# Two-layer decoder with routed experts: the first feed-forward's expert rows go to eight planes instead of three accumulating buffers

## Chip, cores and metric

The kernel runs on one core of one Trainium2 chip. The metric is device time in microseconds (us); lower is better. The time of a kernel is the median of several runs. Instruction times come from one profiled execution, recorded by the hardware profiler, and are counted from its first instruction.

## The reference, cut to what matters

Two decoder layers in sequence, each with self-attention, cross-attention against a context of 77 tokens, and a feed-forward of one shared and eight routed experts. There are 4 batches of 512 tokens, model width 128, expert width 512. Everything is float32. The change is about the first feed-forward, in which each expert has its own list of tokens, chosen as the 4,096 largest of all 8 x 2,048 gate values, so that a token can be with any number of experts from none to eight:

```python
def _L0_ffn_ref(x, gate_weight, W1, b1, W2, b2, Ws1, bs1, Ws2, bs2):
    xf = x.reshape(-1, Dd)
    S = xf.shape[0]
    scores = jax.nn.softmax(xf @ gate_weight.T, axis=-1).T
    vals, idx = jax.lax.top_k(scores.reshape(-1), S * CAPACITY)      # CAPACITY = 2
    gate = jnp.zeros((Ee, S), x.dtype).at[idx // S, idx % S].add(vals)
    h = jax.nn.gelu(jnp.einsum('sd,edf->esf', xf, W1) + b1[:, None, :], approximate=True)
    y = jnp.einsum('esf,efd->esd', h, W2) + b2[:, None, :]
    out = jnp.einsum('es,esd->sd', gate, y)
    return (out + gelu(xf @ Ws1 + bs1) @ Ws2 + bs2).reshape(Bb, s, Dd)
x = x + _L0_ffn_ref(_layernorm(x, axis=-1), ...)
x = x + _L1_attn_ref(_layernorm(x, axis=-1), ...)
```

The second feed-forward differs in one thing that matters here: each token has exactly two experts.

## The kernel before

One program with hand-written semaphores. `plan()` writes one list of steps, and every engine walks this list and issues its part of each step, so the order in the list is the order on each engine. The steps run through six phases: SELF0, CROSS0, FFN0, SELF1, CROSS1, FFN1.

**The feed-forward.** TensorE works in routed tiles of 128 token slots; there are 39 (`TILES`), each with one expert. For a tile, GpSimd gathers the token rows from memory by an indirect DMA (`gather`, L1078), TensorE transposes a pair of tiles (L1725), step `rup` multiplies by the first weight and adds the bias (L1740, L1428 to L1430: three float16 products for a float32 one), ScalarE applies gelu, step `rdown` multiplies by the second weight, and ScalarE scales the result by the gate into one of eight row buffers (L1393, `ry`, in the memory of `rope`). GpSimd then scatters the 128 rows back to memory by another indirect DMA (L1196 in FFN0, L1199 in FFN1). The gather of tile i + 12 stands behind the scatter of tile i on GpSimd (`AHEAD` is 12). Step i of the loop does `gathered` for tiles i + 2 and i + 3 where i is even, then `rup` of tile i and `rdown` of tile i - 3. SyncE loads the weights of a tile (L878, L884: `ks`, `qs`, `stage` from `halves`). Other work stands between the tiles: the shared expert's remaining tiles, the biases, and in FFN0 the context projections of the second layer.

**Where the rows go in FFN0.** Three buffers `sums` of 2,048 + 128 rows. Tile i is scattered with addition into buffer i % 3, and from the fourth tile on GpSimd first waits until the scatter of tile i - 3 has landed. The rows of unfilled slots go to 128 spare rows. The buffers are cleared in SELF0, in steps `("mT", SELF0, n)` for n = 8, 10 and 13, by SyncE (L898, L899) from a zeroed part of `on`.

**Where the rows go in FFN1.** Two planes in one tensor `routed`, each of `PLANE` = (16 + 39) x 128 rows; the plane says whether the expert is the token's first or second, and the scatter is plain. At the end `load_back` (L987) reads four batches of two pieces of 256 KB, and VectorE adds them to x (L2176).

**Reading back in FFN0.** At `("sum", 0)` SyncE waits for the last eight scatters and issues 12 loads of 256 KB (`load_back0`, L890): batch 0 and 1 into `cross`, batch 2 into `on`, batch 3 into `va`. VectorE adds the three pieces of batch 0 (L2169), then the layer norm of SELF1 begins with `stats` (L1850). For batches 1 to 3, step `("sum", b)` adds the three pieces on GpSimd (L1180), and `stats` of that batch waits for the third (`summed`).

**The order in self-attention.** `stream` numbers the score steps: a head group has 16 of them, a batch 64. Ahead of each batch its preparation (`prep`: layer norm, transposes, projections) is spread over the steps of the batch before; the chain starts at `(b - 1) * 64 - 8`, in SELF1 for b = 1 at 0. `max` steps (TensorE L1512) run 22 ahead of the scores (L1541), through three PSUM banks `mx` that VectorE empties (L1932). GpSimd meanwhile splits the next layer's expert weights into float16 halves: a load (L1032), a cast (L1047), a subtraction (L1053) and a store (L1056), an action each 8 score steps. SyncE stores q and k (L915) and loads them stacked by head (L938).

Of the kernel before, what the change touches and what calls it, by code (L numbers as in the profile page):

```python
# [5 lines left out]
ALU = mybir.AluOpType  # L6
ACT = mybir.ActivationFunctionType
AX = mybir.AxisListType
F32 = mybir.dt.float32
# [34 lines left out]
NSUM = 3  # L44
# [26 lines left out]
           ("spare0", CHUNK)]  # L71
# [25 lines left out]
def plan():  # L97
# [29 lines left out]
    def stream(ph, maxs, scores, products, prep, stacks, lead, gap, ahead, following=()):  # L127
# [30 lines left out]
        for b in range(1, B):  # L158
            ready[b] = chain((b - 1) * G * U - (U // 2 if b > 1 or ph == SELF0 else 0), prep(b))
# [59 lines left out]
    def self_attention(ph, following=()):  # L219
        def prep(b):  # L220

            first = [] if ph == SELF0 else [(1, (("sum", b), 0))]
            return (first + list(zip((1 if ph == SELF0 else 6, 2, 4, 1, 4), norm(ph, b)))
                    + [({"rsum": 1, "rhigh": 2}.get(x[0][0], 3), x) for x in self_project(ph, b)])

        return stream(ph,
               maxs=lambda n: [("max", ph, n, qt, j) for qt in range(QT) for j in range(J)],
               scores=lambda n: [("sc", ph, n, kt, j) for kt in range(QT) for j in SCORE_ORDER],
               products=lambda n: [(("pv", ph, n, kt), J * (kt + 1)) for kt in range(QT)],
               prep=prep, stacks=lambda n: self_stacks(ph, n), lead=22, gap=2, ahead=2, following=following)  # L230
# [162 lines left out]
def build(nc, a):  # L393
# [61 lines left out]
    with ExitStack() as ctx:  # L455
# [23 lines left out]
        sums = [nc.dram_tensor(f"sums{k}", (NT * P + P, D), F32).ap() for k in range(NSUM)]  # L479
# [86 lines left out]
        def hidl(unit):  # L566
# [38 lines left out]
        back0 = [part.rearrange("p (k t d) -> p k t d", k=NSUM, t=QT) for part in  # L605
                 [cross[:, n * NSUM * S:(n + 1) * NSUM * S] for n in range(2)]
                 + [on_words[:, 0:NSUM * S], words[:, 0:NSUM * S]]]

# [22 lines left out]
        expert_pick = sb("expert_pick", [P, TILES])  # L631
        row0 = sb("row0", [P, TILES])
# [131 lines left out]
        def summed(eng, ph, b):  # L764

            if ph == SELF1:
                eng.wait_ge(sem(f"sums_added{b}"), NSUM if b else 1)
            else:
                eng.wait_ge(sem("out_summed"), done("out", ph - 1, b))
# [76 lines left out]
        def _(sp):  # L846
# [41 lines left out]
            def load_back0(b):  # L888
                for k in range(NSUM):
                    sp.dma_start(back0[b][:, k], sums[k][b * S:(b + 1) * S].rearrange("(t p) d -> p t d", p=P))\  # L890
                        .then_inc(sem(f"back0_loaded{b}{k}"), 16)

            load_pack(1)
            CLEAR_AT = {("mT", SELF0, 8): 0, ("mT", SELF0, 10): 1, ("mT", SELF0, 13): 2}

            def clear(k):
                sp.wait_ge(sem("zeros_set"), 1)
                sp.dma_start(sums[k][0:NT * P].rearrange("(p r) d -> p (r d)", p=P), zeros).then_inc(sem("sums_cleared"), 16)  # L898
                sp.dma_start(sums[k][NT * P:NT * P + P], zeros[:, 0:D]).then_inc(sem("sums_cleared"), 16)  # L899

            issued = {"q": 0, "k": 0}
            for kind, args, hb in steps:
# [69 lines left out]
                if key == ("sum", 0):  # L972
                    for i in range(TILES - NY, TILES):
                        row_stored(sp, FFN0, i)
                    for b in range(B):
                        load_back0(b)
# [22 lines left out]
        def _(pool):  # L999
# [88 lines left out]
            for kind, args, hb in steps:  # L1088
# [75 lines left out]
                if kind == "list" and args[1] == AHEAD // CHUNK - 1:  # L1164
# [4 lines left out]
                    if ph == FFN0:  # L1169
                        pool.wait_ge(sem("sums_cleared"), 32 * NSUM)  # L1170
                    for i in range(AHEAD):
                        gather(ph, i)
                if kind == "sum" and args[0]:
                    b, = args
# [623 lines left out]
        def _(dve):  # L1798
# [41 lines left out]
            for kind, args, hb in steps:  # L1840
# [238 lines left out]
                elif kind == "placed":  # L2079
# [6 lines left out]
                    if args[0] == FFN1:  # L2086
# [5 lines left out]
                elif kind == "list":  # L2092
# [5 lines left out]
                    for n in range(CHUNK):  # L2098
# [7 lines left out]
                    spare = cst("spare")[:, part_c] if ph == FFN1 else cst("spare0")  # L2106
                    link(eng.scalar_tensor_tensor(unfilled[:], place_in[:, part_c], float(P), spare, ALU.is_ge, ALU.mult))
                    eng.tensor_tensor((target, row0)[LAYER[ph]][:, part_c], token[:, part_c], unfilled[:], ALU.add)\
                       .then_inc(sem("targets_known"), 1)
# [94 lines left out]
def constants():  # L2204
# [32 lines left out]
    put("spare0", NT * P - P + np.arange(P)[:, None])  # L2237
# [94 lines left out]
```

## Time and profile before

| | us |
|---|---|
| median of 3 runs | 1125.68 |
| lowest, highest run | 1117.5, 1132.32 |
| the profiled execution's own time | 1115.29 |
| its span, first to last instruction | 1113.5 |

The profiled execution is 10.4 us shorter than the median and 2.2 us shorter than the lowest run shown. In its trace the first feed-forward's routed tiles stand at about 455 to 565 us, SELF1 begins at 577 us, and the second feed-forward's routed tiles stand at 1000 to 1100 us. How to read it: "busy" is the time that an engine's instructions ran; "idle before" is the wait ahead of a group and after the arrow what ended it; "issue" is a wait that the profile can't put down to another engine. PEclk is the granted clock of TensorE as a share of its full 2.4 GHz, so that 0.50 is 1.2 GHz.

### The profile page before, as it was taken

Reading aid. Unit: us, or ns where it says so; the run is one execution under the profiler, and the core shown is the slowest. Engines: PE = TensorE matmul, PEld = TensorE weight load, DVE = VectorE, ACT = ScalarE, POOL = GpSimd, SP = SyncE. Lnnn points to the kernel's source line nnn. Section 1 sums busy time; section 2 is a strip of 40 time slices with the busy share of each in tenths; the row PEclk is TensorE's granted clock in tenths of the full one; section 3 lists DMA queues with packets and bytes.
Section 4 is the critical chain, followed back from the end, with each engine's and each line's share of the span. In section 5 each row is a group of like instructions: output and inputs, shape, how many; then the busy total and the mean of one; then the engine's idle time right before and its main releaser. Section 6 shows DMA issues by size and latency. Waiting matters only on the chain.

```text
span 1113.5 us, 23772 instructions
## 1 busy us (share of the span) xinstructions
PE 908.8 (82%) x7597; PEld 486.5 (44%) x7597; DVE 767.7 (69%) x2174; ACT 635.5 (57%) x1214; POOL 379.9 (34%) x371
## 2 busy tenths in 40 slices
PE   5988888988889788887718998989878998568893
PEld 1222223223445454786611222222236777358782
DVE  5789898873456577776326887978826654887753
ACT  1477777866667710556613777777765444435662
POOL 7143633120100411788842453530000000046763
PEclk8599999979999889999955898999999999789997
DMA  6052524101110002788862333220000000046876
GB/s 212 1 176 77 174 86 137 61 1 34 53 44 25 20 1 69 176 228 225 208 143 61 97 94 120 77 74 6 1 1 1 10 11 10 13 117 219 261 237 214
DMA packets 80635, 105.16 MB, mean 94 GB/s; under 512 B 13008, under 2 KB 52977, under 8 KB 79940
## 3 DMA queue, kind: packets, MB, share of 16 engines
q1 hardware_dynamic: 66164, 75.08, 21.6%
q0 software_dynamic: 14352, 28.57, 10.2%
q8 instruction: 66, 1.08, 0.4%
q14 instruction: 53, 0.43, 0.1%
HBM read 75.62 MB, written 28.52 MB: 94 GB/s over the span
## 4 chain that ended last, share of the span: by engine, by line
PE 50%; DVE 15%; issue 7%; DMA 5%; ACT 5%; POOL 3%; SPq 1%; ACTq 0%; DVEq 0%; POOLq 0%
PE pv L1565 8%; PE mx L1512 6%; DVE mneg L1932 3%; PE small L1541 3%; PE small L1428 3%; PE small L1430 2%; PE small L1429 2%; PE mx L1428 2%; PE small L1572 1%; PE small L1740 1%; PE mx L1429 1%; PE mx L1430 1%; PE small L1600 1%; PE mx L1660 1%; DMA sums<-rope,target 1%
## 5 line engine op out<-in xcount | busy, mean ns | idle before, releaser
L1296 ACT ACTIVATE pt<-small 128x512 f32<-128x512 f32 (+1 forms) x608 | 331.1, 598 | 167.3 <-PE small L1541 102.9
L1932 DVE TENSOR_REDUCE mneg<-mx 128x1 f16<-128x512 f32 x512 | 322.5, 685 | 54.7 <-PE mx L1512 53.8
L1512 PE MATMUL mx<-ks,qs 32*128 32x512 f16 x512 | 142.3, 415 | 33.2 <-DVE mneg L1932 29.2
L1565 PE MATMUL pv<-pt,va 128*32 128x512 f32 x1024 | 146.5, 646 | 2.6 <-ACT pt L1296 2.3
L1541 PE MATMUL small<-qm,ks 32*128 32x512 f16 x512 | 129.0, 396 | 5.3 <-ACT pt L1296 5.2
L1512 PEld LDWEIGHTS mx<-ks,qs 32*128 32x128 f16 x512 | 34.0, 92 | 214.0 <-issue 208.9
L1078 POOL DMA_INDIRECT on<-tokens,source x78 | 79.9, 1025 | 82.5 <-issue 46.6
L1094 POOL TENSOR_SCALAR veps<-mv 128x4 f32<-128x4 f32 x24 | 6.1, 252 | 276.5 <-DVE mv L1857 276.5
L1378 ACT ACTIVATE va<-small 128x512 f32<-128x512 f32 x78 | 46.6, 597 | 52.5 <-PE small L1430 51.1
L1740 PE MATMUL small<-of_expert,b1r 128*128 128x128 f16 x312 | 71.1, 228 | 5.7 <-DVE cl L2140 3.0
L1114 POOL TENSOR_TENSOR cl<-cf,ch 128x512 f16<-128x512 f32 (+1 forms) x17 | 19.2, 1131 | 152.9 <-ACT ch L1212 152.9
L1196 POOL DMA_INDIRECT sums<-rope,target x39 | 62.8, 1609 | 15.4 <-issue 9.2
L2163 DVE TENSOR_TENSOR va<-va 128x512 f16<-128x512 f32 x78 | 51.8, 686 | 8.1 <-ACT va L1212 8.0
L1212 ACT ACTIVATE ch<-small 128x256 f16<-128x256 f32 (+1 forms) x40 | 14.9, 373 | 63.4 <-PE small L1725 63.3
L1927 DVE TENSOR_REDUCE mnegb<-mx 128x4 bf16<-128x308 f32 x64 | 29.1, 471 | 29.9 <-PE mx L1506 29.7
L1199 POOL DMA_INDIRECT routed<-rope,target x39 | 39.8, 1019 | 27.7 <-ACT rope L1393 22.3
L1212 ACT ACTIVATE va<-va 128x512 f16<-128x512 f32 x78 | 48.4, 623 | 0.0
L1430 PE MATMUL small<-ch,ks 128*128 128x128 f16 x208 | 47.8, 230 | 0.0
L1429 PE MATMUL small<-cl,ks 128*128 128x128 f16 x208 | 47.7, 229 | 0.0
L1428 PE MATMUL small<-ch,ks 128*128 128x128 f16 x208 | 47.6, 229 | 0.0
L1541 PEld LDWEIGHTS small<-qm,ks 32*128 32x128 f16 x512 | 34.5, 94 | 27.5 <-issue 17.0
L1987 DVE TENSOR_TENSOR cross<-small,va 128x512 f16<-128x512 f32 x32 | 22.0, 689 | 33.4 <-ACT va L1212 33.4
(340 smaller groups left out, 2324.3 us busy)
## 6 DMA issues: line engine op xcount, KB each, us to landing
ks<-halves SPq DMA_DIRECT2D x52, 256.0 KB
qs<-halves SPq DMA_DIRECT2D x52, 256.0 KB
stage<-halves SPq DMA_DIRECT2D x52, 256.0 KB
qs<-planes SPq DMA_DIRECT2D x46, 128.0 KB, 2.2
planes<-ch SPq DMA_DIRECT2D x40, 128.0 KB, 2.4
stage<-in_w POOLq DMA_DIRECT2D x9, 512.0 KB, 4.3
on<-in_w POOLq DMA_DIRECT2D x9, 512.0 KB, 3.9
halves<-wsplit POOLq DMA_DIRECT2D x8, 512.0 KB, 2.9
```

The costliest lines, as they stand in the source:

```text
L1078: eng.indirect_dma_start(gathered[:, to, 0:n], None, rows[:, :], bass.IndirectOffsetOnAxis(ap=source[:, i:i + 1], axis=0))\
L1196: eng.indirect_dma_start(sums[i % NSUM][:, :], at_row, ry[:, k % NY, :], None, compute_op=ALU.add)\
L1212: return eng.activation(out, in_, ACT.Copy)
L1296: eng.activation(pt[0:rows, t % NPT, :], small[0:rows, score_bank[u], :], ACT.Exp, scale=scale)\
L1428: mm(out, lh, rh, start=start, stop=False)
L1429: mm(out, lh, rl, start=False, stop=False)
L1430: return mm(out, ll, rh, start=False, stop=stop)
L1512: mm(mx[:, u % NMX, :], qs[r, slot_of[ph, n], tile(qt)], ks[r, ks_slot[ph, n], :], start=True, stop=True)\
L1541: mm(small[:, score_bank[u], :], ks[r, ks_slot[ph, n], tile(kt)], qm[r, n % 2, :], start=True, stop=True)\
L1565: last = mm(out, vals, pt[:, t, :], start=kt == 0, stop=kt == QT - 1)
L1740: mm(out, b1r[:, tile(ft)], of_expert[:, i:i + 1].to_broadcast([P, P]), start=True, stop=False)
L1932: eng.tensor_reduce(mneg[:, n % 2, qt, r:r + 1], mx[:, u % NMX, :], AX.X, ALU.max, negate=True)\
```

## The change

Each expert has its own plane in one tensor `sums` of 8 x `PLANE` rows. A token is at most once with an expert, so nothing has to be added in memory: the scatters are plain, without the wait for tile i - 3. The target row is the token's row plus `PLANE` times the expert, for which VectorE gets one small operation at `placed` and one more per list of three tiles (13 lists). All eight planes are cleared, one 1 MB store each, at `("mT", SELF0, 6)` to `("mT", SELF0, 13)`. For each batch eight pieces are read back instead of three: batch 0 into `cross` and batch 1 into `va` at once, batch 2 and 3 into the same two later, once batch 0 and 1 have been added. The additions of batch 1 to 3 on GpSimd are eight instead of three, in four steps of two, two score steps apart, and the preparation chain in SELF1 starts 8 score steps earlier.

```diff
-NSUM = 3
+NSUM = E // 2
@@ stream
-            ready[b] = chain((b - 1) * G * U - (U // 2 if b > 1 or ph == SELF0 else 0), prep(b))
+            ready[b] = chain((b - 1) * G * U - (U if ph == SELF1 and b > 1 else U // 2 if b > 1 or ph in (SELF0, SELF1) else 0), prep(b))
@@ self_attention
-            first = [] if ph == SELF0 else [(1, (("sum", b), 0))]
+            first = [] if ph == SELF0 else [(2, (("sum", b, k), 0)) for k in range(NSUM)]
@@ build
-        sums = [nc.dram_tensor(f"sums{k}", (NT * P + P, D), F32).ap() for k in range(NSUM)]
+        sums = nc.dram_tensor("sums", (E * PLANE, D), F32).ap()
-        back0 = [part.rearrange("p (k t d) -> p k t d", k=NSUM, t=QT) for part in
-                 [cross[:, n * NSUM * S:(n + 1) * NSUM * S] for n in range(2)]
-                 + [on_words[:, 0:NSUM * S], words[:, 0:NSUM * S]]]
+        back0 = [part[:, 0:E * S].rearrange("p (k t d) -> p k t d", k=E, t=QT) for part in (cross, words, cross, words)]
@@ SyncE
             def load_back0(b):
                 for k in range(NSUM):
-                    sp.dma_start(back0[b][:, k], sums[k][b * S:(b + 1) * S].rearrange("(t p) d -> p t d", p=P))\
-                        .then_inc(sem(f"back0_loaded{b}{k}"), 16)
+                    for e in (2 * k, 2 * k + 1):
+                        rows = sums[e * PLANE + b * S:e * PLANE + (b + 1) * S]
+                        sp.dma_start(back0[b][:, e], rows.rearrange("(t p) d -> p t d", p=P)).then_inc(sem(f"back0_loaded{b % 2}{k}"), 16)
-            CLEAR_AT = {("mT", SELF0, 8): 0, ("mT", SELF0, 10): 1, ("mT", SELF0, 13): 2}
+            CLEAR_AT = {("mT", SELF0, 6 + e): e for e in range(E)}
                 if key == ("sum", 0):
                     for i in range(TILES - NY, TILES):
                         row_stored(sp, FFN0, i)
-                    for b in range(B):
-                        load_back0(b)
+                    load_back0(0)
+                    load_back0(1)
+                if kind == "sum" and args[0] and args[1] == 0 and args[0] + 1 < B:
+                    sp.wait_ge(sem(f"sums_added{args[0] - 1}"), E if args[0] > 1 else 1)
+                    load_back0(args[0] + 1)
@@ GpSimd
-                    for k in range(NSUM):
-                        pool.wait_ge(sem(f"back0_loaded{b}{k}"), 16)
-                        eng.tensor_tensor(xb, xb, back0[b][:, k], ALU.add).then_inc(sem(f"sums_added{b}"), 1)
-                        pool.wait_ge(sem(f"sums_added{b}"), k + 1)
+                    pool.wait_ge(sem(f"back0_loaded{b % 2}{k}"), 32 * (b // 2 + 1))
+                    for e in (2 * k, 2 * k + 1):
+                        if e:
+                            pool.wait_ge(sem(f"sums_added{b}"), e)
+                        eng.tensor_tensor(xb, xb, back0[b][:, e], ALU.add).then_inc(sem(f"sums_added{b}"), 1)
                     if ph == FFN0:
-                        if i >= NSUM:
-                            row_stored(pool, ph, i - NSUM)
-                        eng.indirect_dma_start(sums[i % NSUM][:, :], at_row, ry[:, k % NY, :], None, compute_op=ALU.add)\
+                        eng.indirect_dma_start(sums[:, :], at_row, ry[:, k % NY, :], None)\
@@ VectorE
+                    if ph == FFN0:
+                        link(eng.tensor_tensor(row0[:, part_c], token[:, part_c], unfilled[:], ALU.add))
+                        dve.wait_ge(sem("planes_chosen"), 1)
+                        eng.tensor_tensor(target[:, part_c], row0[:, part_c], expert_rows[:, part_c], ALU.add)\
+                           .then_inc(sem("targets_known"), 1)
                 elif key == ("sum", 0):
-                    for k in range(NSUM):
-                        dve.wait_ge(sem(f"back0_loaded0{k}"), 16)
-                        link(eng.tensor_tensor(xb, xb, back0[0][:, k], ALU.add))
+                    for e in range(E):
+                        if e % 2 == 0:
+                            dve.wait_ge(sem(f"back0_loaded0{e // 2}"), 32)
+                        link(eng.tensor_tensor(xb, xb, back0[0][:, e], ALU.add))
```

The order on two engines shows what moves. GpSimd before, at the start of SELF1 (the first two rows end the projections of batch 0; `x<-x,cross` are the additions of batch 1; L1032, L1047, L1053 and L1056 split expert weights):

```order
L1114 TENSOR_TENSOR cl<-cf,ch 128x512
L1114 TENSOR_TENSOR cl<-rope,ch 128x512
L1032 DMA on<-in_w 128x1024
L1180 TENSOR_TENSOR x<-x,cross 128x512 x3
L1032 DMA stage<-in_w 128x1024
L1047 CAST wsplit<-on 128x2x512
L1094 TENSOR_SCALAR veps<-mv 128x4
```

And GpSimd after the change, from the store ahead of batch 2's additions to the layer norm of batch 2 (L1060 is the store of the split weights, L1036 the load, L1051 the cast, L1057 the subtraction, L1186 the addition):

```order
L1060 DMA halves<-on 128x2048
L1186 TENSOR_TENSOR x<-x,cross 128x512 x6
L1036 DMA on<-in_w 128x1024
L1051 CAST wsplit<-stage 128x2x512
L1186 TENSOR_TENSOR x<-x,cross 128x512 x2
L1057 TENSOR_TENSOR wsplit<-stage,wsplit 128x2x512
L1060 DMA halves<-wsplit 128x2048
L1098 TENSOR_SCALAR veps<-mv 128x4
```

In the kernel before, the same place reads so:

```order
L1056 DMA halves<-on 128x2048
L1032 DMA on<-in_w 128x1024
L1047 CAST wsplit<-stage 128x2x512
L1180 TENSOR_TENSOR x<-x,on 128x512 x3
L1053 TENSOR_TENSOR wsplit<-stage,wsplit 128x2x512
L1056 DMA halves<-wsplit 128x2048
L1094 TENSOR_SCALAR veps<-mv 128x4
```

Six of the eight additions now stand ahead of the load and the cast, where none stood, and two behind them. SyncE around `("sum", 0)`, first before and then after the change (`sums` are the pieces read back, L915 stores q and k, L938 loads them stacked):

```order
L890 DMA cross<-sums 128x4x128 x6
L890 DMA on<-sums 128x4x128 x3
L890 DMA va<-sums 128x4x128 x3
L915 DMA planes<-ch 16x8x512 x2
L915 DMA planes<-cl 16x8x512
L915 DMA planes<-ch 16x8x512
L915 DMA planes<-cl 16x8x512
L915 DMA planes<-ch 16x8x512
L938 DMA qs<-planes 128x512 x3
```

```order
L891 DMA cross<-sums 128x4x128 x8
L891 DMA va<-sums 128x4x128 x8
L915 DMA planes<-ch 16x8x512 x2
L915 DMA planes<-cl 16x8x512
L915 DMA planes<-ch 16x8x512
L915 DMA planes<-cl 16x8x512
L915 DMA planes<-ch 16x8x512
L938 DMA qs<-planes 128x512
L891 DMA cross<-sums 128x4x128 x8
L938 DMA qs<-planes 128x512 x2
```

Sixteen loads stand where twelve stood, and batch 2's eight stand between the first and the second load of stacked q.

## Rows read from the trace of the kernel before

**Rows 1.** Windows of both routed loops; busy us per engine, clock, DMA share, GB/s.

```profile
core 0: us, PE busy (x) PEld busy (x) DVE busy (x) ACT busy (x) POOL busy (x), PEclk, DMA share, GB/s
455.00:565.00 110.00, 85.47 (x1225) 78.23 (x1225) 65.37 (x232) 67.41 (x152) 87.45 (x64) 0.94 0.84 208
1000.00:1100.00 100.00, 83.22 (x1280) 77.83 (x1277) 64.81 (x259) 59.71 (x134) 68.00 (x66) 0.97 0.73 232
```

**Rows 2.** Groups by source line on POOL: min/median/max ns, first and last start.

```profile
L1196 POOL DMA_INDIRECT sums<-rope,target x39: 1551/1587/1872, 456.5 to 567.3; - x39
...
L1199 POOL DMA_INDIRECT routed<-rope,target x39: 968/987/1385, 1002.4 to 1098.5; - x39
```

**Rows 3.** Timeline, POOL, first feed-forward: start us, us, instruction, idle before.

```profile
521.64 0.98 POOL L1078 DMA_INDIRECT on<-tokens,source  x1 [0.30 <-issue]
...
534.57 0.99 POOL L1078 DMA_INDIRECT on<-tokens,source  x1 [0.31 <-issue]
```

**Rows 4.** Waits of TensorE in the first routed loop (455 to 562 us).

```profile
L1725 PE MATMUL small<-const,on 128*128 128x128 f32 x33 | 7.0, 291 | 9.1 <-issue 8.0 <-DVE token L2102 1.1
```

**Rows 5.** Timeline, PE: the transposes that waited, and matmuls behind the first.

```profile
526.77 0.41 PE L1725 MATMUL small<-const,on 128*128 128x128 f32 x2 [2.80 <-issue]
...
529.23 0.31 PE L1430 MATMUL mx<-qs,va 128*128 128x128 f16 x1
529.34 0.31 PE L1428 MATMUL mx<-qs,va 128*128 128x128 f16 x1
...
531.16 0.22 PE L1429 MATMUL mx<-stage,va 128*128 128x128 f16 x1
```

**Rows 6.** Timeline, ACT: first and last scaled row of either loop.

```profile
455.87 0.37 ACT L1393 ACTIVATE rope<-mx,slot_gate 128x128 f32<-128x128 f32 x1
...
561.08 0.37 ACT L1393 ACTIVATE rope<-mx,slot_gate 128x128 f32<-128x128 f32 x1 [1.88 <-PE mx L1430]
1001.71 0.37 ACT L1393 ACTIVATE rope<-mx,slot_gate 128x128 f32<-128x128 f32 x1 [0.33 <-PE mx L1430]
...
1097.24 0.37 ACT L1393 ACTIVATE rope<-mx,slot_gate 128x128 f32<-128x128 f32 x1 [1.60 <-PE mx L1430]
```

**Rows 7.** Timeline, DVE: the operation that the added ones resemble.

```profile
441.62 0.16 DVE L2108 TENSOR_TENSOR target<-token,unfilled 128x3 uint32<-128x3 f32 x1
```

**Rows 8.** Timeline, SP: loads of the scattered rows in both feed-forwards.

```profile
570.73 3.13 SPq L890 DMA_DIRECT2D cross<-sums  x6
573.90 4.10 SPq L890 DMA_DIRECT2D on<-sums  x3
...
1100.82 2.03 SPq L987 DMA_DIRECT2D wf<-routed  x4
```

**Rows 9.** From issue to landing of the 12 loads at L890.

```profile
DMA to landing us min/median/max: 2.9/5.0/6.3
```

**Rows 10.** Timeline, DVE: the additions of the loaded pieces.

```profile
573.63 0.69 DVE L2169 TENSOR_TENSOR x<-x,cross 128x512 f32<-128x512 f32 x1 [15.48 <-DMA cross<-sums]
...
576.19 0.69 DVE L2169 TENSOR_TENSOR x<-x,cross 128x512 f32<-128x512 f32 x1 [0.97 <-DMA cross<-sums]
...
1107.70 2.98 DVE L2176 TENSOR_TENSOR x<-x,on 128x512 f32<-128x512 f32 x4
```

**Rows 11.** POOL and DVE around batch 2's additions in SELF1.

```profile
648.35 0.56 POOL L1056 DMA_DIRECT2D halves<-on  x1 [0.30 <-POOL on L1053]
651.83 0.53 POOL L1032 DMA_DIRECT2D on<-in_w  x1 [2.91 <-PE small L1541]
...
653.35 3.97 POOL L1180 TENSOR_TENSOR x<-x,on 128x512 f32<-128x512 f32 x3
...
658.58 0.86 DVE L1850 BATCH_NORM_STATS2 stats<-x 128x6 f32<-128x128 f32 x4
```

**Rows 12.** Waits of VectorE, 600 to 720 us: waited us in total, times, longest.

```profile
DVE mneg L1932 <- PE mx L1512: 17.0, 21, 2.8
```

**Rows 13.** Window of 5 us from the issue of the first clear.

```profile
130.00:135.00 5.00, 4.50 (x25) 1.68 (x26) 3.73 (x8) 2.28 (x4) 1.84 (x2) 0.66 0.98 380
```

More of the change, by code:

```diff
@@ L70 @@
            ("block", P), ("below", P), ("upto", P), ("minus_tile", TILES), ("slotno", TILES), ("first", 1), ("maxrow", 1), ("eno", E),
-           ("spare0", CHUNK)]
+           ]
           + [(f"or{k}", 3) for k in BITS])
@@ L631, in build @@
         expert_pick = sb("expert_pick", [P, TILES])
+        expert_rows = sb("expert_rows", [P, TILES])
         row0 = sb("row0", [P, TILES])
@@ L766, in summed @@
             if ph == SELF1:
-                eng.wait_ge(sem(f"sums_added{b}"), NSUM if b else 1)
+                eng.wait_ge(sem(f"sums_added{b}"), E if b else 1)
             else:
@@ L889, in load_back0 @@
                 for k in range(NSUM):
-                    sp.dma_start(back0[b][:, k], sums[k][b * S:(b + 1) * S].rearrange("(t p) d -> p t d", p=P))\
-                        .then_inc(sem(f"back0_loaded{b}{k}"), 16)
+                    for e in (2 * k, 2 * k + 1):
+                        rows = sums[e * PLANE + b * S:e * PLANE + (b + 1) * S]
+                        sp.dma_start(back0[b][:, e], rows.rearrange("(t p) d -> p t d", p=P)).then_inc(sem(f"back0_loaded{b % 2}{k}"), 16)
             load_pack(1)
-            CLEAR_AT = {("mT", SELF0, 8): 0, ("mT", SELF0, 10): 1, ("mT", SELF0, 13): 2}
+            CLEAR_AT = {("mT", SELF0, 6 + e): e for e in range(E)}
             def clear(k):
                 sp.wait_ge(sem("zeros_set"), 1)
-                sp.dma_start(sums[k][0:NT * P].rearrange("(p r) d -> p (r d)", p=P), zeros).then_inc(sem("sums_cleared"), 16)
-                sp.dma_start(sums[k][NT * P:NT * P + P], zeros[:, 0:D]).then_inc(sem("sums_cleared"), 16)
+                sp.dma_start(sums[k * PLANE:k * PLANE + NT * P].rearrange("(p r) d -> p (r d)", p=P), zeros)\
+                    .then_inc(sem("sums_cleared"), 16)
             issued = {"q": 0, "k": 0}
@@ L1169, in _ @@
                     if ph == FFN0:
-                        pool.wait_ge(sem("sums_cleared"), 32 * NSUM)
+                        pool.wait_ge(sem("sums_cleared"), 16 * E)
                     for i in range(AHEAD):
@@ L1173, in _ @@
                 if kind == "sum" and args[0]:
-                    b, = args
+                    b, k = args
                     xb = x[:, b * QT:(b + 1) * QT, :]
@@ L2085, in _ @@
                     dve.sem_inc(sem("experts_known"), 1)
-                    if args[0] == FFN1:
+                    if args[0] == FFN0:
+                        eng.tensor_scalar(expert_rows[:], expert_of[:], float(PLANE), None, ALU.mult).then_inc(sem("planes_chosen"), 1)
+                    else:
                         eng.tensor_scalar(expert_pick[:], expert_of[:], -1.0, float(E), ALU.mult, ALU.add)\
@@ L2105, in _ @@
                     eng.tensor_copy(source[:, part_c], token[:, part_c]).then_inc(sem("slots_known"), 1)
[L2106 to L2109, printed above, removed]
+                    link(eng.scalar_tensor_tensor(unfilled[:], place_in[:, part_c], float(P), cst("spare")[:, part_c],
+                                                  ALU.is_ge, ALU.mult))
+                    if ph == FFN0:
[3 more added lines that the diff above has]
+                           .then_inc(sem("targets_known"), 1)
+                    else:
+                        eng.tensor_tensor(row0[:, part_c], token[:, part_c], unfilled[:], ALU.add).then_inc(sem("targets_known"), 1)
                 elif kind == "top2":
@@ L2236, in constants @@
     put("eno", np.arange(E))
-    put("spare0", NT * P - P + np.arange(P)[:, None])
     put16("tokbase", (np.arange(P) % NT * P)[:, None])
```

## The prediction

> **What bounds the kernel now.** I read the windows of both routed loops first, because they do nearly the same work: 39 tiles each, TensorE busy 85.5 us in one and 83.2 us in the other [rows 1]. GpSimd (POOL) is busy 87.5 us of 110 in the first and 68.0 us of 100 in the second. The groups by line say why: a scatter with addition takes 1587 ns, a plain one 987 ns [rows 2]. Each indirect DMA has 0.30 us of issue ahead of it, and a gather takes 0.98 us [rows 3], so a tile with both costs POOL 1.59 + 0.98 + 0.60 = 3.17 us in the first loop and 0.99 + 0.98 + 0.60 = 2.57 us in the second. ScalarE scales its first row at 455.87 us and its last at 561.08 us, 105.2 us apart; in the second loop the same takes 1097.24 - 1001.71 = 95.5 us [rows 6], 2.5 us a tile. So POOL is slower than the rest of the pipeline in the first loop and falls behind.
>
> The lag shows in two places. The first is late in the loop: TensorE idles 8.0 us ahead of its transposes, in three waits [rows 4]. One of them, 2.80 us, ends at 526.77, which is 5.1 us after POOL began the gather at 521.64; a second gather of this kind begins at 534.57 [rows 3, 5]. These gathers stand behind POOL's backlog of scatters. The second is the end: ScalarE has the last row at 561.08, but POOL starts its last scatter at 567.3 [rows 2], and SyncE issues the first load of the sums at 570.73 [rows 8].
>
> **The change, part by part.** The profiled execution took 1115.29 us, 1.8 us around a span of 1113.5.
>
> *The tail of the loop.* From ScalarE's last row to the first load it is 570.73 - 561.08 = 9.65 us now. The second feed-forward, with plain scatters, has 1100.82 - 1097.24 = 3.58 us for the same [rows 6, 8]. The last 12 tiles have no gather, so POOL needs 1.29 us for each and keeps up with any pace seen. -6.1 us; it could be 1 us less if a few scatters still queue.
>
> *The transposes' waits.* With 2.57 us a tile POOL has no backlog to carry, and the 8.0 us go. The wait also lowered TensorE's clock: behind it the matmuls stand 0.11 us apart and last 0.31 us, where later ones last 0.22 us [rows 5]. 0.11 us for 128 columns is the level of 1.2 GHz, half of 2.4 GHz. The rows at this level run for about 3.4 us, half of which, 1.7 us, would be saved. What is late next is the weights and TensorE itself, as in the second loop, where ScalarE's rows span 9.7 us less. I take -9.0, between 8.0 and 9.7. Ends: 0 if something else, such as the weight loads at a DMA share of 0.84 [rows 1], comes just as late; -11 if the lighter scatter traffic also helps the weights.
>
> *VectorE's added operations.* Fourteen of about 0.16 us [rows 7]. One at `placed` and those of the first lists stand on the chain that starts the loop: one plus three or four, +0.8 us with their links. The others run in a loop where VectorE is busy 65 of 110 us [rows 1] and cost nothing. If that cover were gone, they would add 1.5 us.
>
> *Reading back batch 0.* Now three pieces: the last addition ends at 576.19 + 0.69 = 576.88, 6.15 us after the first issue [rows 8, 10]. With eight, six issues take 3.13 us, a load after them starts some 1.2 us later (three take 4.10 us with the next one's start) [rows 8], so the eighth is issued at about +4.4; landing takes a median 5.0 us [rows 9], giving +9.4, and its pair of additions 1.5 us more, +10.9 to +11.1. That is +5.0 us, all on the path, since SELF1 can't start without batch 0. From below, the second feed-forward adds eight pieces on VectorE by 1107.70 + 2.98 = 1110.68, 9.9 us after its first issue: +3.7 us. From above, a landing of 6.3 us [rows 9] and issues at 1.37 us: about +7 us. Batch 1's eight loads are queued behind batch 0's and are wanted only by POOL, after the projections. SyncE's stores of q and k have to wait for the norm and the projections of batch 0, by when the queue should be empty: 0.
>
> The issue and landing rows stand for 256 KB pieces in 512-byte rows. The Trainium skill speaks against such reads ("DMA: Bandwidth & Descriptors", section Bandwidth): it has 6.15 us of DMA time for a transfer of 1 MB and advises batches of 1 MiB or more. By its figure the 2 MB of batch 0 would take an estimated 12.3 us, and this term would be nearer +9 than +5 us. Three pieces in 6.15 us and eight in 9.9 us, in this trace, are quicker, so the sum stays with the rows.
>
> *The additions on GpSimd.* Batch 1 to 3 get eight instead of three, at 3.97 / 3 = 1.32 us each [rows 11]: +6.6 us of POOL a batch. Batch 1 has room: in the new order its additions stand right behind batch 0's projections, and VectorE has 29 reductions of about 0.7 us ahead of its `stats`. For batch 2, POOL's store ends at 648.35 + 0.56 = 648.91. Six additions take it to 656.8, the load and the cast (653.35 - 651.83 = 1.5 us) to 658.4, two more additions to 661.0. VectorE reached `stats` at 658.58 [rows 11], and one 0.7 us reduction earlier in the new order, at 657.9. So VectorE waits 3.2 us there, and behind it stand the reductions that free TensorE's three `mx` banks. Batch 3 repeats the pattern. TensorE can go on for some three banks, and VectorE had 17.0 us of waits for TensorE in 120 us [rows 12], so a part is made up later. I take 2 us a batch: +4 us. Ends: 0 if the banks cover it, +6.4 if nothing is made up. The split weights are delayed by as much and have hundreds of us to go: 0.
>
> The Trainium skill's rule ("GPSIMD Engine Reference", section Engine selection) gives elementwise additions to VectorE, as GpSimd is about twice as slow for two inputs. The rows agree: 1.32 us against 0.69 us. Fifteen more on POOL instead of VectorE cost more engine time; in the sum only the waits for them count, so it does not change.
>
> *The clears.* Eight stores of 1 MB instead of three and their small ones. The window that begins with the first clear has a DMA share of 0.98, yet TensorE is busy 4.50 of 5 us [rows 13], and loads of q and k are issued a head group ahead. 0 us; from above +3 if one of the five more delays a stack of keys that is wanted at once. Batch 2's eight loads now stand before two loads of stacked q; the first of these is wanted some 15 score steps later: 0.
>
> *Sum:* -6.1 - 9.0 + 0.8 + 5.0 + 4.0 + 0 = -5.3 us, 1110.0 us against 1115.29. The median of the runs shown is 1125.68, 10.4 us above the profiled execution, so on that scale it is 1120.4. I predict 1120 us. The ends of the terms, not all at once, give -13 to +9.
>
> **The rivals.**
>
> *A larger gain.* All the costs are at their lower ends: SELF1 absorbs the additions, batch 0 costs 3.7, and the loop reaches the second one's pace: -6.1 - 9.7 + 0.8 + 3.7 + 0 = -11.3, 1114 us. For it: the similar loop really has that pace, and VectorE's idle time in SELF1. Against: VectorE waits at a place with 3 us of lateness and has only three banks of cover.
>
> *The additions decide: slower.* Place: `stats` of batch 2 and 3 on VectorE. Without them the sum is -9.3 us, so the kernel is slower once each batch's lateness costs more than 4.65 us. The price reaches 6.6 us a batch if the whole added POOL time comes through, and 13.2 - 9.3 = +3.9 us, 1130 us. For it: TensorE and VectorE are both near full here, and any late wait of POOL shifts all eight. Against: POOL is idle 2.9 us just ahead of the load in these rows, so at most 3.2 us are late.
>
> *Weights bound the loop.* The tile loop keeps its pace because the weight loads, not the gathers, end last once POOL is quick; only the tail is won: -6.1 + 0.8 + 5.0 + 4.0 = +3.7, 1129 us. For it: the DMA share of 0.84. Against: the second loop moves the same weights at 232 GB/s with a share of 0.73 and is 9.7 us shorter.
>
> *The change does not remove the scatter's price.* If the 1587 ns came from the target's size and not from the addition, POOL would stay at 3.17 us a tile. The plain scatters into `routed`, with the same source and 128 rows, take 987 ns, which speaks against it; it would give +9.8, 1135 us.
>
> **How the numbers follow.** My forecast 0.50, the larger gain 0.20, the additions 0.14, the weights 0.11, the unchanged scatter 0.05. The predicted time is that of the likeliest, 1120 us. Runs of the same kernel were 1117.5 to 1132.3, so some 8 us below and 7 us above the median are scatter; with -13 to +9 this gives a range of 1105 to 1133 us, and in it the rivals up to the weights. About 2%, 22 us, is what a measurement of this kernel can tell from no change. None of the cases reaches it by itself: faster 0.05, within 0.91, slower 0.04.
>
> **What would show it.** Right: plain scatters near 1.0 us; no wait of TensorE above 2 us ahead of the gathered tiles' transposes late in the loop; 3.5 to 4 us from ScalarE's last row to the first load of the sums, and 10 to 12 us from there to the eighth addition; a VectorE wait of 2 to 4 us for GpSimd's additions ahead of `stats` in batch 2 and 3, and none in batch 1; SELF0 of the same length. Wrong: ScalarE's rows still spanning 103 us or more (the waits were not POOL's), a wait for `sums` loads on GpSimd in batch 2 or 3, TensorE waits for `ks` or `qs` behind the clears, or `stats` waits over 4.65 us.

## The result and the profile after

| | before | after |
|---|---|---|
| median, us (runs) | 1129.28 (20) | 1130.99 (20) |
| lowest, highest, us | 1109.72, 1139.72 | 1121.68, 1144.02 |
| profiled execution, us | 1115.29 | 1139.12 |
| its span, us | 1113.5 | 1137.3 |

The comparison pairs undisturbed runs of both kernels on the same chip, and the profile of after fell on a disturbed, longer one. Its ratio is 1.0093, 95% interval [1.0061, 1.0125]: the change makes the kernel slower by about 10 us (7 to 14). The two medians in the table, 1.7 us apart, are not paired in this way and don't give the size. A repetition gave 1.0055 [1.0015, 1.0095], about 6 us (2 to 11). Both lie within 2% of no change. The prediction, a gain of 5.3 us, had the wrong sign. The 24 us between the two profiled executions aren't the effect. So single stages are compared below, and the sizes come from the ratios.

The first feed-forward did what was asked of it. The windows of both routed loops [rows 1]:

```profile
474.00:577.00 103.00, 82.17 (x1223) 74.98 (x1220) 65.99 (x240) 66.55 (x151) 67.93 (x66) 0.98 0.72 223
1026.00:1126.00 100.00, 79.91 (x1276) 74.71 (x1272) 63.64 (x257) 58.64 (x132) 67.74 (x66) 0.98 0.75 233
```

The groups of indirect DMAs on POOL (busy us, mean ns; compare rows 2), and TensorE's transposes of the gathered tiles with their idle time (rows 4):

```profile
L1198 POOL DMA_INDIRECT sums<-rope,target x39 | 39.8, 1021 | 26.2 <-ACT rope L1395 18.0 <-issue 8.2
L1201 POOL DMA_INDIRECT routed<-rope,target x39 | 39.8, 1019 | 25.3 <-ACT rope L1395 19.2 <-issue 6.1
```

```profile
L1727 PE MATMUL small<-const,on 128*128 128x128 f32 x33 | 6.6, 280 | 1.7 <-DVE token L2106 1.6
```

POOL is busy 68 us in either loop now, a scatter into eight planes costs what one into two costs, and POOL waits for ScalarE's rows instead of lagging behind them. The transposes wait 1.7 us instead of 9.1. ScalarE's first and last row of the loop, in the timeline [rows 6]:

```profile
474.55 0.37 ACT L1395 ACTIVATE rope<-mx,slot_gate 128x128 f32<-128x128 f32 x1 [0.18 <-PE mx L1432]
...
571.70 0.37 ACT L1395 ACTIVATE rope<-mx,slot_gate 128x128 f32<-128x128 f32 x1 [1.07 <-PE mx L1432]
```

They are 97.15 us apart, 105.2 before. Then the pieces are read back by SyncE and added by VectorE [rows 8, 10]:

```profile
575.90 6.06 SPq L891 DMA_DIRECT2D cross<-sums  x8
582.00 6.88 SPq L891 DMA_DIRECT2D va<-sums  x8
...
603.16 5.32 SPq L891 DMA_DIRECT2D cross<-sums  x8
651.54 7.82 SPq L891 DMA_DIRECT2D va<-sums  x8
```

```profile
579.67 1.42 DVE L2179 TENSOR_TENSOR x<-x,cross 128x512 f32<-128x512 f32 x2 [9.77 <-DMA cross<-sums]
...
586.45 1.42 DVE L2179 TENSOR_TENSOR x<-x,cross 128x512 f32<-128x512 f32 x2 [0.33 <-DMA cross<-sums]
```

From ScalarE's last row to the first load it is 4.20 us (9.65 before), and from there to the end of the eighth addition 587.87 - 575.90 = 11.97 us (6.15 before). From ScalarE's first row to the end of batch 0's additions the feed-forward takes 113.3 us instead of 121.0, a gain of 7.7.

The loss is in SELF1, from the first exponential of self-attention to the first of cross-attention: 250.75 us after, 236.6 before. The timeline of POOL around the additions of batch 2, and of VectorE and TensorE at the same place [rows 11]:

```profile
662.27 2.62 POOL L1186 TENSOR_TENSOR x<-x,cross 128x512 f32<-128x512 f32 x2
665.06 2.62 POOL L1186 TENSOR_TENSOR x<-x,cross 128x512 f32<-128x512 f32 x2 [0.17 <-POOL x L1186]
667.85 2.61 POOL L1186 TENSOR_TENSOR x<-x,cross 128x512 f32<-128x512 f32 x2 [0.17 <-POOL x L1186]
670.40 0.55 POOL L1036 DMA_DIRECT2D on<-in_w  x1
670.95 1.05 POOL L1051 CAST wsplit<-stage 128x1024 f16<-128x1024 f32 x1
671.95 2.62 POOL L1186 TENSOR_TENSOR x<-x,cross 128x512 f32<-128x512 f32 x2
```

```profile
674.61 0.87 DVE L1852 BATCH_NORM_STATS2 stats<-x 128x6 f32<-128x128 f32 x4 [3.23 <-POOL x L1186]
```

```profile
671.53 0.37 PE L1514 MATMUL mx<-ks,qs 32*128 32x512 f16 x1 [0.65 <-DVE mneg L1934]
...
672.05 1.06 PE L1567 MATMUL pv<-pt,va 128*32 128x512 f32 x8
676.22 0.58 PE L1514 MATMUL mx<-ks,qs 32*128 32x512 f16 x1 [3.11 <-DVE mneg L1934]
...
679.77 1.84 PE L1567 MATMUL pv<-pt,va 128*32 128x512 f32 x8
681.54 0.40 PE L1514 MATMUL mx<-ks,qs 32*128 32x512 f16 x3
```

Eight additions, a load and a cast stand in one row on POOL, and `stats` of batch 2 waits 3.23 us for the last of them. Behind `stats` stand VectorE's reductions, which free the three `mx` banks, so TensorE stops for 3.11 us. Behind the stop the same matmul takes 0.58 us instead of 0.37, and eight of L1567 take 1.84 us instead of 1.06: the lower of TensorE's two levels, 1.2 GHz. The higher one is back at 681.54, 5.3 us after the stop. The Trainium skill ("TensorE: Matmul & The Clock Gate", Part 1) calls the half rate the default that activity lifts; here the activity was absent for 3.11 us, and the rows agree. Batch 3 has a stop of the same length, but the half rate behind it lasts some 17 us:

```profile
739.45 0.58 PE L1514 MATMUL mx<-ks,qs 32*128 32x512 f16 x1 [3.11 <-DVE mneg L1934]
...
754.14 1.94 PE L1567 MATMUL pv<-pt,va 128*32 128x512 f32 x8
...
757.52 0.39 PE L1514 MATMUL mx<-ks,qs 32*128 32x512 f16 x2
```

The second profile of the same kernel (`after_again`) has 5.2 and again some 17 us. A long stop isn't needed for the half rate either. In the kernel before it appears behind a wait of 0.87 us:

```profile
684.45 0.58 PE L1512 MATMUL mx<-ks,qs 32*128 32x512 f16 x1 [0.87 <-DVE mneg L1932]
```

The list of waits from 600 to 800 us (us in total, times, longest) has the two waits of `stats` and the stops of TensorE behind them [rows 12]:

```profile
DVE mneg L1934 <- PE mx L1514: 31.2, 40, 2.5
PE mx L1514 <- DVE mneg L1934: 19.8, 29, 3.1
...
DVE stats L1852 <- POOL x L1186: 6.5, 2, 3.2
```

In the kernel before, `stats` doesn't wait, and TensorE's longest wait for VectorE there is 0.9 us.

### The profile page after: what moved, and what is told of

It is laid out like the page before. It is cut to its first block, busy times and chain, and to the rows that moved or that the text cites. A ratio compares the mean times of both kernels' runs of the same rounds, so it can differ in the third digit from the quotient of the medians.

```text
span 1137.3 us, 23830 instructions
## 1 busy us (share of the span) xinstructions
PE 930.5 (82%) x7597; PEld 485.7 (43%) x7597; DVE 774.9 (68%) x2193; ACT 635.5 (56%) x1214; POOL 375.7 (33%) x386
## 4 chain that ended last, share of the span: by engine, by line
PE 50%; DVE 15%; issue 8%; DMA 7%; ACT 4%; POOL 4%; SPq 2%; POOLq 0%; DVEq 0%; ACTq 0%
PE pv L1567 9%; PE mx L1514 6%; PE small L1543 4%; DVE mneg L1934 3%; PE small L1430 2%; DMA ks<-halves 2%; PE small L1432 2%; PE small L1431 2%; PE small L1574 2%; POOL x L1186 2%; PE mx L1430 1%; PE small L1602 1%; PE mx L1662 1%; DMA qs<-planes 1%; PE small L1742 1%
## 5 line engine op out<-in xcount | busy, mean ns | idle before, releaser
L1567 PE MATMUL pv<-pt,va 128*32 128x512 f32 x1024 | 158.1, 693 | 2.5 <-ACT pt L1298 2.3
L1543 PE MATMUL small<-qm,ks 32*128 32x512 f16 x512 | 132.2, 425 | 5.0 <-ACT pt L1298 5.0
L1198 POOL DMA_INDIRECT sums<-rope,target x39 | 39.8, 1021 | 26.2 <-ACT rope L1395 18.0
L1201 POOL DMA_INDIRECT routed<-rope,target x39 | 39.8, 1019 | 25.3 <-ACT rope L1395 19.2
```

The lines of the kernel that those rows point to most:

```text
L1543: mm(small[:, score_bank[u], :], ks[r, ks_slot[ph, n], tile(kt)], qm[r, n % 2, :], start=True, stop=True)\
L1567: last = mm(out, vals, pt[:, t, :], start=kt == 0, stop=kt == QT - 1)
```

## The experiments

Three explanations stood against each other. Theory A: late additions on GpSimd stop VectorE and with it TensorE, in SELF1, and TensorE's clock falls behind the stops, so that the loss is larger than the waits. Theory B: the five more clears hurt SELF0, which was 16 us longer in the profiled execution of after. Theory C: the waits cost their own length and nothing more. Each kernel was timed beside the kernel before on the same chip.

**Additions earlier** (`sums_early`). Batch 2 and 3 are added eight score steps earlier, `stats` stays where it was.

```diff
-            ready[b] = chain((b - 1) * G * U - (U if ph == SELF1 and b > 1 else ...
+            ready[b] = chain((b - 1) * G * U - (U + 8 if ph == SELF1 and b > 1 else ...
-            return (first + list(zip((1 if ph == SELF0 else 6, 2, 4, 1, 4), norm(ph, b)))
+            return (first + list(zip((1 if ph == SELF0 else 6 if b == 1 else 14, 2, 4, 1, 4), norm(ph, b)))
```

> The changed kernel with the additions of batch 2 and 3 on GpSimd placed 8 score steps earlier, and `stats` where it was; nothing else. Theory A (the waits of VectorE for the additions, with what they do to TensorE's clock, are the main cost): the two waits of 3.2 us ahead of `stats` vanish, SELF1 gets 8 to 14 us shorter than in the changed kernel's profile (250.8 us from the first to the last self-attention exponential stretch), and the ratio to the kernel before falls from 1.009 to about 1.000. Theory B (the cost lies in SELF0 with the clears): the waits vanish, but the ratio stays within 0.003 of 1.009. Theory C (the waits cost just their 6.4 us, the clock follows its own course): ratio about 1.004.

Ratio 0.9962 [0.9925, 0.9999]. `stats` has no wait for POOL left, and TensorE's longest wait for VectorE in SELF1 is 0.9 us. Moving the additions turned a loss into a small gain. Against the two measurements of after the time falls by about 15 and 10 us for 6.5 us of waits removed, which is A's direction and at least A's size. C's ratio of 1.004 and B's of about 1.009 lie above the interval.

**Clears elsewhere** (`clears_later`). The eight clears move from SELF0 to the steps that find the gates' threshold, the rest is as in after.

```diff
-            CLEAR_AT = {("mT", SELF0, 6 + e): e for e in range(E)}
+            CLEAR_AT = {("bit", BITS[e]): e for e in range(E)}
```

> The changed kernel with its eight clears issued after CROSS0, where DMA is almost idle (steps `bit` of FFN0), instead of in SELF0; nothing else. Theory A: the clears cost little, under 3 us, ratio 1.006 to 1.009. Theory B (the clears delay loads of stacked q and k and so lower TensorE's clock in SELF0): the stretch up to the first exponential of CROSS0 falls from 290.9 us to about 275 us, ratio about 0.998. From either: no DMA wait of TensorE in SELF0 beyond the 0.2 us of the kernel before.

Ratio 1.0022 [0.9972, 1.0071]. The interval overlaps that of either run of after, so this run alone doesn't settle the clears. Its SELF1 is as long as after's (251.2 us), with the same two waits (3.2 and 3.3 us). SELF0, without a clear in it, ended (by the first exponential of cross-attention) at 286.5 us, much like after's 290.9: its length in after's profile doesn't come from the clears.

**Both edits** (`both`).

The two diffs above together.

> Both of the above edits together. Theory A: ratio 0.996 to 1.000, no better than sums_early alone by more than 3 us. Theory B: as clears_later. If both costs are real and add up: ratio about 0.990 (the tile loop's 8.1 us and the tail's 5.5 us, less 5.8 us for batch 0 and 1 to 2 us at the loop's start, net some 6 us, or more with the clock).

Ratio 0.9919 [0.9875, 0.9964], 9 us (4 to 14) faster than before.

**The scatter alone** (`scatter_only`). The kernel before, with plain scatters into planes, but only three planes cleared and read back, so five experts' rows are left out of the sum.

```diff
-                        if i >= NSUM:
-                            row_stored(pool, ph, i - NSUM)
-                        eng.indirect_dma_start(sums[i % NSUM][:, :], at_row, ry[:, k % NY, :], None, compute_op=ALU.add)\
+                        eng.indirect_dma_start(sums[:, :], at_row, ry[:, k % NY, :], None)\
```

> The kernel before with only the scatter changed: plain, into the expert's plane. It leaves out the clearing and reading of five of the eight planes (three are cleared and read, as before), so it lacks those experts' rows. All theories: ScalarE's rows span about 97 us instead of 105 us, 4 us from its last row to the first load of the sums instead of 9.65 us, the rest as before; ratio 0.987 to 0.989 (12 to 14 us). If the loop's gain is given back later by a lower clock, the ratio is above 0.993.

Ratio 0.9843 [0.9788, 0.9898], 18 us (11 to 24) faster. From ScalarE's first row to the end of batch 0's additions it takes 105.5 us, 15.5 less than before. The plain scatter is worth this much; the price of eight planes is paid in reading and adding.

**The changed kernel again** (`after_again`).

> The changed kernel unaltered, beside the next three on the same chip. Theory A and B alike: ratio to the kernel before 1.006 to 1.012; in its profile two waits of 3.2 us ahead of `stats` and one DMA wait of 1.2 to 1.3 us of TensorE in SELF0. If this one comes out below 1.004, the first comparison was a draw and the later ratios have to be read with that spread.

Ratio 1.0055 [1.0015, 1.0095], with the two waits of 3.2 us. Its SELF0 ended at 274.5 us, as in before (274.56). The 16 us in the first profile of after were of that execution and not of the kernel: TensorE's granted clock from 0 to 275 us was 0.84 in it, and 0.91 in before and here.

**Additions later** (`sums_late`). The distances of `sums_early` turned the other way, by three steps.

```diff
-            ready[b] = chain((b - 1) * G * U - (U if ph == SELF1 and b > 1 else ...
+            ready[b] = chain((b - 1) * G * U - (U - 3 if ph == SELF1 and b > 1 else ...
-            return (first + list(zip((1 if ph == SELF0 else 6, 2, 4, 1, 4), norm(ph, b)))
+            return (first + list(zip((1 if ph == SELF0 else 6 if b == 1 else 3, 2, 4, 1, 4), norm(ph, b)))
```

> The changed kernel with the additions of batch 2 and 3 three score steps later and `stats` where it was. Theory A with the factor that sums_early showed (6.5 us of waits gone, about 14 us of time): the two waits grow from 3.2 to about 5.5 us each, 4.6 us more, and the time by 7 to 10 us, ratio 1.015 to 1.018 if after_again is 1.009. Theory C (a wait costs only itself): +4 us, ratio 1.012.

Ratio 1.0084 [1.0044, 1.0124]. The edit didn't do what it was meant to: the two waits are 3.2 us as in after, 6.5 together. On GpSimd the eight additions of batch 2 still begin right behind the same store of split weights; two of them only change places with the load and the cast, and the row takes as long. So it says nothing on longer waits, and is a third measurement of after's pattern.

**Waits alone** (`waits_only`). The kernel before, with four further additions on POOL in batch 2 and 3 and `stats` waiting for them. They go into a piece that has been used already, so x is untouched.

```diff
+                    for k in range(4 if b > 1 else 0):
+                        eng.tensor_tensor(back0[b][:, 2], back0[b][:, 2], back0[b][:, 0], ALU.add).then_inc(sem(f"sums_added{b}"), 1)
+                        pool.wait_ge(sem(f"sums_added{b}"), NSUM + k + 1)
```

> The kernel before with four more additions of 1.32 us on GpSimd behind the three of batch 2 and of batch 3 (they add into a piece that is no longer needed), and `stats` waiting for them; nothing else is changed and the output is the same. VectorE should wait 653.35 + 7 x 1.32 - 658.6, about 4 us, in each of the two batches. Theory A: TensorE's clock falls behind each wait, the time grows by 1.5 to 2.5 times the 8 us, ratio 1.011 to 1.018. Theory C: ratio about 1.007. Theory B: below 1.004.

`stats` waits 4.1 us twice, and TensorE 4.0 us twice. Ratio 1.0124 [1.0073, 1.0175], 14 us (8 to 20) for 8.2 us of waits. That waits alone cost time is shown. That they cost more than their length isn't: C's 1.007 is at the interval's edge, and in the profile SELF1 is 7.4 us longer than before's, less than the waits. Behind either stop TensorE is at half rate for 6.5 us, yet its busy time in SELF1 is 206.3 us, against 207.7 in before, which has stretches at half rate elsewhere.

**Clears alone** (`clears_only`). The kernel before, with five extra clears of 1 MB into another tensor, at the places of after.

```diff
-            CLEAR_AT = {("mT", SELF0, 8): 0, ("mT", SELF0, 10): 1, ("mT", SELF0, 13): 2}
+            CLEAR_AT = {("mT", SELF0, 6 + e): e for e in range(E)}
```

> The kernel before with five more clears of 1 MB, into memory that nothing reads, at the eight places of the changed kernel; nothing else. Theory A: TensorE waits 1.2 us for a load of stacked q once in SELF0, the time grows by 1 to 3 us, ratio 1.001 to 1.003. Theory B: ratio 1.006 or more, with a lower clock in SELF0.

Ratio 1.0007 [0.9961, 1.0052]. Theory B has fallen: the clears cost at most some 6 us and most likely one wait. A cost of a few us isn't excluded, and `clears_later`, which was 4 to 8 us faster than after, leaves room for one. TensorE waits once for stacked q behind them, 1.2 us here and 1.3 us in after. In after it looks so:

```profile
182.11 0.60 PE L1514 MATMUL mx<-ks,qs 32*128 32x512 f16 x2 [1.29 <-DMA qs<-planes]
...
184.11 0.61 PE L1514 MATMUL mx<-ks,qs 32*128 32x512 f16 x2
```

The first 0.60 us are two matmuls of 0.38 and 0.37 us, 0.23 us apart, at the higher level: the granted clock from 182 to 183 us is 1.00. The 0.61 us are two side by side at the lower level (0.50 from 184 to 186 us). In `clears_only` the clock stays at 1.00 for 6 us behind the wait, so one such wait doesn't always bring the half rate.

**Waits doubled** (`waits_double`). Eight further additions instead of four; in this one too they go into a used piece, so x stays what it was, other than the expectation has it.

> The kernel before with eight further additions of a zero-effect kind in place of four, for batch 2 and for batch 3 on GpSimd, with stats waiting for the last (they add a piece a second time, so x of these batches is not the reference's). With four, VectorE waited 4.1 us twice, and the ratio was 1.0124 [1.0073, 1.0175]. Eight add about 5.3 us more to each wait: some 9.4 us twice, 18.8 us in all. Theory A (each us of a late stats is passed on in full and more, since TensorE's clock falls behind its idle time): SELF1 some 25 to 32 us longer than before's 236.6 us, ratio about 1.022 to 1.028. Theory A' (the clock's part is a fixed price of each stop, however long, and only the idle time grows): SELF1 +18 to +22 us, ratio about 1.018 to 1.021. Rival (VectorE and TensorE make most of a stop up): the stops' 18.8 us come back in part, SELF1 +12 us or less, ratio at most 1.014.

`stats` waits 9.4 us twice. Ratio 1.0283 [1.0189, 1.0377], 32 us (21 to 42) for 18.8 us of waits; SELF1 took 269.2 us, 32.5 more than before. The rival that most of a stop is made up is out, since even the interval's lower end, 21 us, is above the waits. Between A and A' the ratio's interval doesn't decide; SELF1's length is A's (19.0 us more idle time of TensorE and 13.0 us more busy time), but one profile's length holds the clock's own variation too. TensorE in this run, behind the stop:

```profile
686.10 0.58 PE L1515 MATMUL mx<-ks,qs 32*128 32x512 f16 x1 [9.37 <-DVE mneg L1935]
...
690.92 0.61 PE L1515 MATMUL mx<-ks,qs 32*128 32x512 f16 x3
...
692.48 0.38 PE L1515 MATMUL mx<-ks,qs 32*128 32x512 f16 x1
```

This stop is followed by 6.4 us at half rate and the second by 6.6, where after has 5.3 and some 17 behind stops a third as long. So the length of a stop doesn't set the length of the half rate behind it.

**Both edits again** (`both_again`).

> The same kernel as in the run both, a second time beside other runs of the kernel before: additions of batch 2 and 3 eight score steps earlier, clears beside the bit steps. Terms that held: loop -8.1, tail -5.5, batch 0 +5.8, together -7.8 us, with no wait of stats for GpSimd. Theory A expects a ratio of 0.990 to 0.996. If the first result (0.9919) was the luck of one chip, it comes out at 0.997 or above.

Ratio 0.9956 [0.9911, 1.0000], 5 us (0 to 10) faster. The gain of `both` is confirmed in sign, and is nearer to 5 to 9 us than surely 9. `sums_early`, without the moved clears, is about as good.

**All of them together.** TensorE's idle time in SELF1 is the length of its window less TensorE's busy time, in a row like these, of before and of after:

```profile
605.00:842.00 237.00, 207.66 (x1379) 65.58 (x1378) 183.03 (x377) 171.66 (x326) 63.34 (x64) 0.94 0.17 55
```

```profile
616.00:867.00 251.00, 214.35 (x1378) 65.69 (x1377) 184.19 (x377) 171.93 (x325) 75.70 (x74) 0.89 0.20 61
```

It is 29.3 us before and 36.7 us after, and the busy time 207.7 and 214.4 us for the same matmuls, with a granted clock of 0.94 and 0.89. The table has for each kernel: the feed-forward from the first row to batch 0 added; the waits of `stats` for POOL; TensorE's idle and busy time in SELF1; what the feed-forward, the idle time and a clears' wait add up to against before; and what the ratio gives, times 1125 us.

| kernel | feed-forward | `stats` waits | TensorE idle | TensorE busy | sum without busy | measured |
|---|---|---|---|---|---|---|
| before | 121.0 | 0 | 29.3 | 207.7 | | |
| scatter_only | 105.5 | 0 | 28.1 | 210.9 | -16.7 | -18 |
| clears_only | 120.8 | 0 | 28.5 | 209.5 | +0.2 | +1 |
| both | 110.4 | 0 | 30.8 | 209.2 | -9.1 | -9 |
| both_again | 113.1 | 0 | 30.8 | 210.2 | -6.4 | -5 |
| sums_early | 112.6 | 0 | 31.0 | 217.1 | -5.4 | -4 |
| after | 113.3 | 6.5 | 36.7 | 214.4 | +1.0 | +10 |
| after_again | 113.4 | 6.5 | 36.7 | 213.3 | +1.1 | +6 |
| sums_late | 112.0 | 6.5 | 35.8 | 214.2 | -1.2 | +9 |
| clears_later | 113.5 | 6.5 | 35.7 | 215.3 | -1.1 | +2 |
| waits_only | 120.2 | 8.2 | 37.7 | 206.3 | +7.6 | +14 |
| waits_double | 121.9 | 18.8 | 48.3 | 220.7 | +19.9 | +32 |

Where `stats` doesn't wait, the stage sums give the measured time to within 2 us. In the six kernels where it waits, idle time grows by the wait and little else, and the measured time is 3 to 12 us above the sum, 7 us in the mean of the four with 6.5 us of waits. A single row's interval, some 4 to 10 us either way, is too wide for more; the pattern over eleven kernels is what carries it.

What the rest consists of is argued and not shown. In five of the six it has the size of TensorE's added busy time, which is 5.6 to 7.6 us in the four and 13.0 us in `waits_double`: the same matmuls at a lower clock. But two profiles don't fit. `waits_only` has no added busy time and 6 us above its sum, and `sums_early` has 9.4 us of it without a stop and only 1 us above. The busy time is one execution's and the measured time is that of many, so either can be chance.

## Why the prediction was wrong

**The failed step: the additions on GpSimd.** The prediction found the place and the size of the wait closely: 3.2 us at `stats` of batch 2 and 3, none for batch 1. Then it said that TensorE can go on for some three banks, that a part is made up later, and took 2 us a batch, +4 us. SELF1 came out 14 us longer in both profiles of the changed kernel (250.75 and 250.6 us for 236.6). The runs showed no cover: TensorE stood still 3.11 of the 3.23 us. A likely reason is that the three banks are no stock here: TensorE already waits for VectorE 24 times from 600 to 800 us in before (11.7 us in all), so it uses up the banks as fast as VectorE frees them. The 17.0 us in which VectorE waited for TensorE were spread over 21 waits [rows 12] and didn't shorten anything afterwards. Idle time grew by 7.4 us in after, and in `waits_double` by 19.0 us for 18.8 us of waits.

**What the step left out: the clock.** The prediction credited the clock when a wait of 2.80 us went, with 1.7 us from matmuls at half rate [rows 5], and charged nothing where it put in two waits of 3.2 us. In after's profile TensorE's busy time in SELF1 is 6.7 us longer for the same matmuls, beside 7.4 us more idle time. How much of the 6.7 us the stops bring stays open, as `waits_only` and `sums_early` say different things on it. The slower rival, "The additions decide", set its point at 4.65 us a batch and its price at up to 6.6 in added POOL time. The kernel did become slower at the place that it names, at about 7 us a batch in these profiles, though by 3.2 us of lateness and not by all of the POOL time. Its argument against itself, that only 3.2 us are late, counted the wait and not what follows it.

**The terms that held.** The tail: -5.5 us for -6.1. The transposes' waits: ScalarE's rows span 8.1 us less, for -9.0. Plain scatters at 1.02 us and the POOL pace: right, and the rivals on the weights and on an unchanged scatter fell with them.

**Batch 0: +5.8 us for +5.0.** Here the page "DMA: Bandwidth & Descriptors" of the Trainium skill stood against the rows, with an estimate nearer +9. The rows were closer, though the read was slower than they gave: eight pieces and their additions took 12.0 us, while the second feed-forward does it in 9.9 us with no other batch queued behind. The upper end of about +7 doesn't come out of the terms named for it, two issues of 1.37 us and a landing of 6.3 us: they give about +6.2.

**The clears: 0 expected, one wait found.** TensorE waited 1.3 us for stacked q, one of the signs that the prediction had named for being wrong, within the +3 us of its upper end. **VectorE's added operations** take 0.16 us each as priced; what they cost at the loop's start wasn't told apart.

With the terms measured in after's profile, and 0.8 us for VectorE as predicted, the sum is -8.1 - 5.5 + 0.8 + 5.8 + 14.1 + 1.3 = +8.4 us, between the two measurements of +10 and +6. With only the idle time, 7.4 us in place of 14.1, it is +1.7 us: in either case the gain is gone.

What stays open: the size of the loss within 2 to 14 us, since the two comparisons' intervals overlap and neither is narrower; what the clears cost, between nothing and some 6 us; and what the stops cost beyond their length. The half rate behind two stops of 3.11 us lasted 5.3 and 17 us, and these runs don't show what decides it.

## What to carry to other kernels

When an edit adds a wait on an engine that frees buffers for a busy TensorE, charge the full wait, and give the matmuls at a lower clock behind it a range, with the same rows by which a removed wait is credited. Here the measured price of two stops was 3 to 12 us above their idle time, each figure uncertain by 4 to 10 us. Idle time that the feeding engine has on average is no cover unless it stands between the late operation and the next buffer that is wanted. Work moved to a slower engine wants its deadline moved too: the same sixteen additions eight score steps earlier turned 6 to 10 us of loss into about 4 us of gain (`sums_early`).

## What the runs showed of the hardware

A plain scatter of 128 rows costs 1021 ns on GpSimd into eight planes and 1019 ns into two, where one with addition costs 1609 ns in the mean. Behind two stops of TensorE of 3.11 us it ran at 1.2 GHz for 5.3 and for some 17 us, behind two of 4.0 us for 6.5 us each, and behind two of 9.4 us for 6.4 and 6.6 us. Behind a wait of 1.29 us the half rate came 0.9 us later in after, and behind one of 1.20 us in `clears_only` it didn't come within 6 us. A row of two matmuls can look like the half rate when they only start apart: the 0.60 us at 182.11 us are two at full rate.

The split of TensorE's time is instructive: its idle time in SELF1 repeats to within 1 us from kernel to kernel with equal waits (36.7, 36.7, 35.8, 35.7), while its busy time for the same matmuls varies from 206.3 to 217.1 us with the granted clock among all kernels but `waits_double`. An added wait of a few us is seen in the idle time of one profile and not in its span.
